# Adding the squares' row to each pair of PSUM banks by two 64-row products

## The chip, the cores and the metric

The kernel runs on one core of one Trainium2 chip. The metric is the device time of one execution in microseconds (us). TensorE (PE in the profile) multiplies matrices, VectorE (DVE), ScalarE (ACT) and GpSimd (POOL) compute and move data between SBUF (128 partitions) and PSUM (eight banks of 128 x 512 f32), and SyncE (SP) issues most DMAs.

## The reference

Four graph layers are added one after the other to x (4096 x 128), with a dense adjacency matrix adj (4096 x 4096). The change touches the fourth alone. Cut to what matters:

```python
z = leaky_relu(_lap_mul(A, x) @ W1 + b1, negative_slope=0.1)
sq = jnp.sum(z * z, axis=-1)
d2 = jnp.maximum(sq[:, None] + sq[None, :] - 2.0 * (z @ z.T), 0.0)
S = jnp.exp(-jnp.sqrt(d2 + 1e-10) / 2.0)
S = jnp.where(ranks < 4, S, 0.0)        # ranks of S in each row, largest first
out = _lap_mul(S + A, x) @ W2 + b2
```

Each node thus looks for its four nearest nodes among all 4096, and these four add to its row of the last product with A.

## The kernel before, in words

Before the distances the kernel sweeps twelve times over halves of adj or its transpose (line 1322), each tile split into a rounded part and a rest in fp32r. Then comes the stage that the change touches.

**Distances.** The 4096 x 4096 matrix z z^T - sq/2 is made in 32 blocks of 128 rows (k), each in four pairs of PSUM banks (c), 1024 columns to a pair. `distances(k, c)` issues eight products of 128 x 512 for a pair: for each of the two banks three with a rounded part and a rest of z (lines 1248 to 1250) and a fourth (line 1251) that adds -sq/2 to every row. The stationary operand of the fourth is `two_rows`, 128 x 128, all zero but for ones on partitions 0 and 32; its moving operand `sq_row` holds the rounded part of -sq/2 on partition 0 and the rest on partition 32. `sq_row` lies in the buffer `lo` and is filled by `spread_squares(h)` (line 464), two DMAs for each half h, issued by SP from `sq_part` (16 partitions x 128 values). The pairs (0, 0) and (0, 1) are issued early, ahead of the turning of the second half of z (line 1220); pair (0, 2) waits for the DMAs of half 1.

**Out of PSUM.** For each pair ACT (`leave`, line 737) scales by 2, subtracts the row's own square and writes 1024 values to `dist`, a ring of three buffers of 4096 columns. The block's first copy waits until the block three before it has been ranked (`ranked`). A pair of banks is used again when ACT has emptied it (`zz_out`); from block 4 on two pairs alternate.

**Ranking.** DVE (`rank`) finds the eight largest of 4096 (MAX8, line 1100) and their places (FIND_INDEX8, line 1102) for each block. Every fourth block, `invert` (line 1107) waits for a root by ACT (line 728), which stands in ACT's order behind the copies of the block after.

**Products laid between.** After block 10 and on, PE also computes the first 16 tiles of the last product with A (`whole`, line 1260, four f32 products of 128 x 512, that the trace shows as eight records), one after each block named in `AFTER`, 16 among blocks 10 to 31.

**Tail.** After the last block is ranked, ACT and POOL settle its weights, POOL scales the rows (line 1183), SP stores them, and POOL issues 128 indirect DMAs (line 1195), four for each block, that fetch the nearest rows; ACT weighs them (line 711), DVE adds them (lines 1086, 1088), PE adds them to the sum (line 1228). Beside it PE runs the other 48 tiles of line 1260. Buffers 2 and 3 of the tiles are one of the `dist` buffers, so tiles 18 and on are loaded only when all 32 blocks have been ranked. The end is the bias and the sum on DVE (lines 1071, 976) and the store of the result.

Of the kernel before, what the change touches and what calls it, by code (L numbers as in the profile page):

```python
# [9 lines left out]
F32 = mybir.dt.float32  # L10
F32R = mybir.dt.float32r
U32 = mybir.dt.uint32
ACT = mybir.ActivationFunctionType
# [5 lines left out]
HALF = N // 2  # L19
HK = NK // 2  # L20
BANK = 512
# [6 lines left out]
DISTS = 3  # L28
# [158 lines left out]
def graph_layers(nc, x, adj, adj_t, w_ball_t, b_ball, w_swish, b_swish, w_in, w_out, w_embed, b_embed,  # L187
# [14 lines left out]
    for s in (LAST, LAST + 1):  # L202
        for t in range(NK):
            if t not in KEPT[s - LAST]:
                n = len(last_no)
# [23 lines left out]
    with ExitStack() as ctx:  # L229
        def sb(name, shape, dt=F32):  # L230
            return ctx.enter_context(nc.sbuf_tensor(name, shape, dt))

        def sem(name):
            return ctx.enter_context(nc.semaphore(name))
# [24 lines left out]
        two_rows = sb("two_rows", [P, P], F32R)  # L259
        sq_part = sb("sq_part", [HK, 2, 2, P], F32R)  # L260
# [8 lines left out]
        sq_row = lo[:, :, :].rearrange("p a n -> p (a n)")  # L269
        dist = [operand[1][:, :, :].rearrange("p k f -> p (k f)"),  # L270
                work[:, :, :].rearrange("p a n -> p (a n)"),
                raw[:, 2:4, :].rearrange("p a n -> p (a n)")]
# [9 lines left out]
        def by_tile(ap):  # L282
            return ap.rearrange("p (k f) -> p k f", f=P)
# [8 lines left out]
        def nat(half):  # L292

            return by_tile(acc(half))
# [32 lines left out]
        setup_v, setup_a, setup_g = sem("setup_v"), sem("setup_a"), sem("setup_g")  # L327
        zt_done, zt_hi, zt_lo = sem("zt_done"), sem("zt_hi"), sem("zt_lo")
        sq_flat, sq_hi, sq_lo = sem("sq_flat"), sem("sq_hi"), sem("sq_lo")
        sq_in = [sem("sq_in0"), sem("sq_in1")]  # L330
        neg_done = sem("neg_done")
        zz_done = sem("zz_done")
# [73 lines left out]
        def pair_of(n):  # L406

            return n % 4 if n < 16 else 2 + n % 2

        def pair_before(n):  # L410

            return max((m for m in range(n) if pair_of(m) == pair_of(n)), default=None)

        def pair(n):

            return ps[:, 2 * pair_of(n):2 * pair_of(n) + 2, :]

        def by_half(ap):
            return ap.rearrange("p (h k) -> p h k", h=2)

        def half_cols(h):

            return slice(h * HALF, (h + 1) * HALF)
# [5 lines left out]
        def group_rows(g):  # L429

            return slice(GROUP * g, GROUP * g + GROUP)
# [9 lines left out]
        def _(sp):  # L441
# [16 lines left out]
            def spread_squares(h):  # L458

                sp.wait_ge(sq_hi, h + 1)  # L460
                sp.wait_ge(sq_lo, h + 1)
                sp.wait_ge(tile_done, lo_end[h] + 1)
                for part in range(2):
                    sp.dma_start(sq_row[32 * part:32 * part + 1, h * HALF:(h + 1) * HALF].bitcast(F32),
                                 sq_part[:, h, part, :].bitcast(F32)).then_inc(sq_in[h], 16)

            def load_last(s, t):

# [42 lines left out]
            for at_ in loads[:2]:  # L511
                load_last(*at_)
            spread_squares(0)
            spread_squares(1)
            for n, at_ in enumerate(loads[2:n_early + 2]):
                load_last(*at_)
# [23 lines left out]
        def _(act):  # L540
# [189 lines left out]
            def leave(k):  # L730

                for c in range(4):
                    n = 4 * k + c
                    act.wait_ge(zz_done, n + 1)
                    if c == 0 and k >= DISTS:
                        act.wait_ge(ranked, 2 * (k - DISTS + 1))
                    nc.scalar.activation(dist[k % DISTS][:, c * 2 * BANK:(c + 1) * 2 * BANK],  # L737
                                         pair(n).rearrange("p b n -> p (b n)"), ACT.Identity,
                                         bias=neg_sq[:, k:k + 1], scale=2.0).then_inc(zz_out, 1)

            def fold_out(e):
# [8 lines left out]
            for s, (mat, half, src, kind) in enumerate(SWEEPS):  # L750
                if s > LAST:
                    break
                if s == LAST:
# [6 lines left out]
                    for q in range(4):  # L760
                        wait(act, "v", s + 1, f"leaky{q}")
                        for k in range(q * QUARTER, (q + 1) * QUARTER):
                            ins = nc.scalar.activation(by_tile(yT)[:, k, :], z[:, HK + k, :], ACT.Square,
                                                       accum_out=z_sq[:, 1, k:k + 1])
# [34 lines left out]
            for k in range(NK):  # L799
                leave(k)  # L800
                g = k // GROUP - 1
                if g >= 0 and k % GROUP == 2:
                    weigh(g)
                if g >= 0 and k % GROUP == 3:
                    root(g)
# [10 lines left out]
        def _(dve):  # L816
# [329 lines left out]

            wait(dve, "a", LAST + 1, "z_sq")
            nc.vector.tensor_scalar(by_half(neg_sq[:, :]), z_sq[:, :, 0:HK], -1.0, None, ALU.mult).then_inc(neg_done, 1)
            for k in range(NK):
                rank(k)  # L1150
# [11 lines left out]
        @block.gpsimd  # L1162
        def _(pool):
            nc.gpsimd.memset(two_rows[:].bitcast(F32), 0.0).then_inc(setup_g, 1)
            nc.gpsimd.memset(eps[:], DIST_EPS).then_inc(setup_g, 1)
            pool.wait_ge(setup_g, 2)
            nc.gpsimd.memset(two_rows[0:1, :].bitcast(F32), 1.0).then_inc(setup_g, 1)
            nc.gpsimd.memset(two_rows[32:33, :].bitcast(F32), 1.0).then_inc(setup_g, 1)

            def settle(g):  # L1170

                b, k = g % 2, group_rows(g)
                pool.wait_ge(ga, len(GA) * g + GA.index("weight") + 1)
                nc.gpsimd.tensor_tensor(pairs[:, b, :, :], near_w[:, k, 0:2], near_w[:, k, 2:4], ALU.add).then_inc(gp, 1)  # L1174
                pool.wait_ge(gp, len(GP) * g + 1)
                nc.gpsimd.tensor_tensor(gs[:, b, 2, :], pairs[:, b, :, 0], pairs[:, b, :, 1], ALU.add).then_inc(gp, 1)
                pool.wait_ge(gp, len(GP) * g + 2)
                nc.gpsimd.tensor_tensor(gs[:, b, 0, :], gs[:, b, 2, :], deg[:, k], ALU.add).then_inc(gp, 1)
                pool.wait_ge(gv, g + 1)
                nc.gpsimd.tensor_tensor(gs[:, b, 2, :], dlast[:, k], droot[:, k], ALU.mult).then_inc(gp, 1)  # L1180
                pool.wait_ge(gp, len(GP) * g + 4)
                for r in range(GROUP):
                    ins = nc.gpsimd.tensor_scalar(operand[0][:, GROUP * g + r, :], operand[0][:, GROUP * g + r, :],
                                                  gs[:, b, 2, r:r + 1], None, ALU.mult)
                ins.then_inc(gp, 1)

            for g in range(NG):
                settle(g)
            for q in rows_out:
                pool.wait_ge(q, 16)  # L1190
            for k in range(NK):
                if k >= NEAR:
                    pool.wait_ge(near_done, 2 * (k - NEAR + 1))
                for t in range(TOPK):
                    nc.gpsimd.indirect_dma_start(near_rows[:, k % NEAR, t, :], None, rows_dram,  # L1195
                                                 bass.IndirectOffsetOnAxis(ap=top_at[:, k, t:t + 1], axis=0)
                                                 ).then_inc(fetched[k % NEAR], 16)
# [3 lines left out]
        def _(pe):  # L1201
# [21 lines left out]
            def near_quarter(e, q):  # L1223
# [5 lines left out]
                                           start=False, stop=True, skip_group_check=True)  # L1229
                steps.did(e, f"near{q}", ins)  # L1230

            def distances(k, c):

                n = 4 * k + c
                if n == 0:
                    pe.wait_ge(setup_g, 4)
                    pe.wait_ge(zt_lo, 1)
                    pe.wait_ge(sq_in[0], 32)
                if n == 2:
                    pe.wait_ge(zt_lo, len(ZT))  # L1240
                    pe.wait_ge(sq_lo, 2)
                    pe.wait_ge(sq_in[1], 32)
                if pair_before(n) is not None:
                    pe.wait_ge(zz_out, pair_before(n) + 1)
                z_hi, z_lo = (zT[:, part, k * P:(k + 1) * P] for part in range(2))
                for j in range(2):
                    cols, bank = slice((2 * c + j) * BANK, (2 * c + j + 1) * BANK), pair(n)[:, j, :]
                    nc.tensor.matmul(bank, z_lo, zT[:, 0, cols], start=True, stop=False)  # L1248
                    nc.tensor.matmul(bank, z_hi, zT[:, 1, cols], start=False, stop=False)  # L1249
                    nc.tensor.matmul(bank, z_hi, zT[:, 0, cols], start=False, stop=False)  # L1250
                    ins = nc.tensor.matmul(bank, two_rows[:], sq_row[:, cols], start=False, stop=True)  # L1251
                ins.then_inc(zz_done, 1)

            def whole(s, t):

# [27 lines left out]
            for h in range(2):  # L1283
                for q in range(4):
                    wait(pe, "a", 0, f"h_{q}{h}")
                    for k in range(q * QUARTER, (q + 1) * QUARTER):
                        ins = nc.tensor.transpose(nat(h)[:, k, :], rows[:, h * HK + k, :], weights["ident"][:])
                    steps.did(0, f"hT_{q}{h}", ins)
                for q in range(4):
                    wait(pe, "v", 0, f"hT_{q}{h}")  # L1290
                    for k in range(q * QUARTER, (q + 1) * QUARTER):
                        ins = nc.tensor.matmul(nat(h)[:, k, :], by_tile(work[:, h, :])[:, k, :], weights["ball"][:],
                                               start=True, stop=True)
# [41 lines left out]
            for q in range(4):  # L1335
                mix_quarter(LAST + 1, q)
            distances(0, 0)
            distances(0, 1)
            for q in range(4):
# [48 lines left out]
```

## Time and profile before

| what | value |
|---|---|
| median of 3 runs | 1739.96 us (1731.03, 1739.96, 1744.2) |
| the profiled execution: its time | 1734.91 us |
| its span | 1733.1 us |
| mean granted TensorE clock | 0.98 of full speed |
| DVE, PE, ACT, POOL busy over the span | 79%, 94%, 65%, 9% |

The span is from the first to the last instruction of the profiled execution; 1.8 us of its time lie outside it. Starts in the rows count from the start of the span. PEld is the load of a stationary operand. Matmuls are pipelined: one is listed for longer than the distance to the next one's start, so the pace of PE is read from starts. The granted clock is 1.00 at 2.4 GHz and 0.50 at 1.2 GHz.

### The profile page before, as it was taken

Reading aid. Unit: us, or ns where it says so; the run is one execution under the profiler, and the core shown is the slowest. Engines: PE = TensorE matmul, PEld = TensorE weight load, DVE = VectorE, ACT = ScalarE, POOL = GpSimd, SP = SyncE. Lnnn points to the kernel's source line nnn. Section 1 sums busy time; section 2 is a strip of 40 time slices with the busy share of each in tenths; the row PEclk is TensorE's granted clock in tenths of the full one; section 3 lists DMA queues with packets and bytes.
Section 4 is the critical chain, followed back from the end, with each engine's and each line's share of the span. In section 5 each row is a group of like instructions: output and inputs, shape, how many; then the busy total and the mean of one; then the engine's idle time right before and its main releaser. Section 6 shows DMA issues by size and latency. Waiting matters only on the chain.

```text
span 1733.1 us, 19442 instructions
## 1 busy us (share of the span) xinstructions
PE 1624.4 (94%) x6714; PEld 1204.0 (69%) x6714; DVE 1368.5 (79%) x1168; ACT 1125.3 (65%) x1301; POOL 150.2 (9%) x200
## 2 busy tenths in 40 slices
PE   2299999999999999999999999999899999989998
PEld 2178677677878777778777787877676777744454
DVE  7788888888888888888888889887699999861132
ACT  6677977776777778877777677766565555532222
POOL 0000000000000000000000000000000100017775
PEclk9599999999999999999999999999899999999999
DMA  5199796898989798999888897979101221249887
GB/s 187 54 352 385 276 371 257 314 340 333 352 300 376 285 382 311 366 329 379 326 326 332 313 370 262 383 275 336 71 1 31 73 73 55 79 141 372 314 305 232
DMA packets 76301, 460.02 MB, mean 265 GB/s; under 512 B 9344, under 2 KB 19008, under 8 KB 22080
## 3 DMA queue, kind: packets, MB, share of 16 engines
q1 hardware_dynamic: 72128, 450.62, 70.5%
q0 software_dynamic: 4096, 8.40, 1.5%
q8 instruction: 45, 0.74, 0.2%
q14 instruction: 32, 0.26, 0.0%
HBM read 454.75 MB, written 4.19 MB: 265 GB/s over the span
## 4 chain that ended last, share of the span: by engine, by line
PE 65%; DVE 13%; ACT 6%; POOL 6%; DMA 5%; issue 4%; SPq 0%; POOLq 0%; ACTq 0%; DVEq 0%
PE ps L1322 49%; POOL operand L1195 6%; DVE lo L881 4%; PE ps L1260 3%; PE ps L1248 3%; PE ps L1250 3%; PE ps L1209 2%; PE ps L1249 2%; DMA raw<-adj_t 2%; PE ps L1251 2%; DVE sm L1102 2%; DVE sm L1100 2%; ACT hi L650 2%; DMA operand<-rows,sm 1%; ACT operand L568 1%
## 5 line engine op out<-in xcount | busy, mean ns | idle before, releaser
L881 DVE TENSOR_TENSOR lo<-raw,hi 128x2048 fp32r<-128x2048 f32 x349 | 798.4, 2290 | 149.6 <-PE ps L1322 108.6
L1322 PE MATMUL ps<-hi,split_x 128*128 128x512 f32 x2928 | 728.9, 391 | 0.0
L1322 PEld LDWEIGHTS ps<-hi,split_x 128*128 128x128 f32 x2928 | 552.0, 189 | 119.9
L650 ACT CAST hi<-raw 128x2048 fp32r<-128x2048 f32 x230 | 437.7, 1913 | 161.5 <-DMA raw<-adj_t 142.5
L1322 PE MATMUL ps<-lo,split_x 128*128 128x512 f32 x1464 | 412.8, 404 | 68.2 <-DVE split_x L1130 45.4
L1322 PEld LDWEIGHTS ps<-lo,split_x 128*128 128x128 f32 x1464 | 259.3, 189 | 163.8 <-issue 56.8
L647 ACT ACTIVATE hi<-raw 128x2048 fp32r<-128x2048 f32 x123 | 235.7, 1917 | 66.8 <-DMA raw<-adj 35.4
L1260 PE MATMUL ps<-raw,operand 128*128 128x512 f32 x472 | 210.2, 600 | 4.6 <-DMA raw<-adj_t 4.6
L1260 PEld LDWEIGHTS ps<-raw,operand 128*128 128x128 f32 x472 | 90.1, 193 | 111.3 <-issue 107.0
L1195 POOL DMA_INDIRECT operand<-rows,sm x128 | 124.2, 971 | 42.1 <-issue 37.2
L1174 POOL TENSOR_TENSOR pairs<-near_w 128x8 f32<-128x8 f32 x8 | 1.6, 202 | 1441.5 <-ACT near_w L723 1441.5
L1086 DVE TENSOR_TENSOR operand<-operand 128x256 f32<-128x256 f32 x32 | 13.6, 426 | 141.8 <-ACT operand L711 136.9
L711 ACT ACTIVATE operand<-operand,near_w 128x128 f32<-128x128 f32 x128 | 40.9, 390 | 128.2 <-DMA operand<-rows,sm 128.2
L1248 PE MATMUL ps<-hi 128*128 128x512 f32 x256 | 108.7, 425 | 6.2 <-DMA lo<-sq_part 3.4
L1250 PE MATMUL ps<-hi 128*128 128x512 f32 x256 | 102.3, 400 | 0.0
L1249 PE MATMUL ps<-hi 128*128 128x512 f32 x256 | 101.2, 395 | 0.0
L1251 PE MATMUL ps<-lo,two_rows 128*128 128x512 f32 x256 | 100.3, 392 | 0.0
L737 ACT ACTIVATE operand<-ps,neg_sq 128x1024 f32<-128x1024 f32 x44 | 48.9, 1116 | 47.0 <-PE ps L1251 44.5
L737 ACT ACTIVATE work<-ps,neg_sq 128x1024 f32<-128x1024 f32 x44 | 48.7, 1114 | 44.5 <-PE ps L1251 44.4
L737 ACT ACTIVATE raw<-ps,neg_sq 128x1024 f32<-128x1024 f32 x40 | 44.6, 1116 | 40.0 <-PE ps L1251 39.9
L1130 DVE TENSOR_TENSOR split_x<-operand,split_x 128x512 fp32r<-128x512 f32 x96 | 65.7, 685 | 0.3
L1248 PEld LDWEIGHTS ps<-hi 128*128 128x128 f32 x256 | 48.6, 190 | 24.0 <-issue 7.3
(212 smaller groups left out, 1270.5 us busy)
## 6 DMA issues: line engine op xcount, KB each, us to landing
raw<-adj_t SPq DMA_DIRECT2D x354, 1024.0 KB, 5.1
raw<-adj SPq DMA_DIRECT2D x64, 1024.0 KB, 5.0
kept<-adj_t SPq DMA_DIRECT2D x5, 1024.0 KB, 7.5
rows<-operand SPq DMA_DIRECT2D x8, 256.0 KB, 5.8
operand<-rows,sm POOLq DMA_INDIRECT x128, 4.9
out<-res SPq DMA_DIRECT2D x8, 256.0 KB, 4.5
weight_ident<-eye SPq DMA_DIRECT2D x1, 64.0 KB, 7.3
weight_ball<-w_ball_t SPq DMA_DIRECT2D x1, 64.0 KB, 4.1
```

The source lines that it names most:

```text
L647: nc.scalar.activation(hi[:, n % HI, :], tile, ACT.Identity, accum_out=sums[:, half, bass.ds(t + BODY * i, 1)]).then_inc(hi_ready, 1)
L650: nc.scalar.copy(hi[:, n % HI, :], tile).then_inc(hi_ready, 1)
L737: nc.scalar.activation(dist[k % DISTS][:, c * 2 * BANK:(c + 1) * 2 * BANK], pair(n).rearrange("p b n -> p (b n)"), ACT.Identity, bias=neg_ ...
L881: nc.vector.tensor_tensor(lo[:, n % LO, :], loaded(s, t), hi[:, n_hi % HI, :].bitcast(F32), ALU.subtract).then_inc(lo_ready, 1)
L1130: nc.vector.tensor_tensor(split_x[:, n % 2, :, 1, :], operand[src][:, bass.ds(GROUP * g + BODY * i, GROUP), :], split_x[:, n % 2, :, 0, :] ...
L1195: nc.gpsimd.indirect_dma_start(near_rows[:, k % NEAR, t, :], None, rows_dram, bass.IndirectOffsetOnAxis(ap=top_at[:, k, t:t + 1], axis=0)) ...
L1248: nc.tensor.matmul(bank, z_lo, zT[:, 0, cols], start=True, stop=False)
L1249: nc.tensor.matmul(bank, z_hi, zT[:, 1, cols], start=False, stop=False)
L1250: nc.tensor.matmul(bank, z_hi, zT[:, 0, cols], start=False, stop=False)
L1251: ins = nc.tensor.matmul(bank, two_rows[:], sq_row[:, cols], start=False, stop=True)
L1260: ins = nc.tensor.matmul(ps[:, 4 * half + b, :], operand[src][:, t, :], loaded(s, t)[:, b * BANK:(b + 1) * BANK], start=(t == 0), stop=Tru ...
L1322: ins = nc.tensor.matmul(ps[:, 4 * half + b, :], w, tile[:, b * BANK:(b + 1) * BANK], start=(t == 0 and j == 0), stop=True, skip_group_che ...
```

## The change

The fourth product of both banks of a pair now comes after all six others, as two products on 64 partitions each: bank 0 takes partitions 0 to 63 of `two_rows` and `sq_row`, bank 1 takes partitions 64 to 127. `two_rows` has ones on partitions 0, 32, 64 and 96. For that the columns of the two banks of a pair lie 1024 apart (`pair_cols`), `sq_row` has the values for bank 0's columns on partitions 0 and 32 and those for bank 1's columns on 64 and 96, filled by four DMAs of 4 KB for each half in place of two of 8 KB, and ACT writes each pair to `dist` as two runs of 512 that are 1024 apart. The number of products stays eight to a pair; POOL has two more memsets in the setup. The diff, cut by the two waits' new counts:

```diff
+        def pair_cols(c, j):
+            start = c // 2 * HALF + j * 2 * BANK + c % 2 * BANK
+            return slice(start, start + BANK)
...
-                for part in range(2):
-                    sp.dma_start(sq_row[32 * part:32 * part + 1, h * HALF:(h + 1) * HALF].bitcast(F32),
-                                 sq_part[:, h, part, :].bitcast(F32)).then_inc(sq_in[h], 16)
+                for a in range(2):
+                    for part in range(2):
+                        row, col = 64 * a + 32 * part, h * HALF + a * 2 * BANK
+                        sp.dma_start(sq_row[row:row + 1, col:col + 2 * BANK].bitcast(F32),
+                                     sq_part[8 * a:8 * a + 8, h, part, :].bitcast(F32)).then_inc(sq_in[h], 16)
...
-                    nc.scalar.activation(dist[k % DISTS][:, c * 2 * BANK:(c + 1) * 2 * BANK],
-                                         pair(n).rearrange("p b n -> p (b n)"), ACT.Identity,
+                    to = dist[k % DISTS][:, half_cols(c // 2)].rearrange("p (j c n) -> p c j n", j=2, c=2)
+                    nc.scalar.activation(to[:, c % 2], pair(n), ACT.Identity,
                                          bias=neg_sq[:, k:k + 1], scale=2.0).then_inc(zz_out, 1)
...
-            nc.gpsimd.memset(two_rows[32:33, :].bitcast(F32), 1.0).then_inc(setup_g, 1)
+            for row in (32, 64, 96):
+                nc.gpsimd.memset(two_rows[row:row + 1, :].bitcast(F32), 1.0).then_inc(setup_g, 1)
...
+            def squares(c, banks):
+                for j in range(2):
+                    own = slice(64 * j, 64 * j + 64)
+                    ins = nc.tensor.matmul(banks[:, j, :], two_rows[own, :], sq_row[own, pair_cols(c, j)],
+                                           start=False, stop=True)
+                return ins
...
                 for j in range(2):
-                    cols, bank = slice((2 * c + j) * BANK, (2 * c + j + 1) * BANK), pair(n)[:, j, :]
+                    cols, bank = pair_cols(c, j), pair(n)[:, j, :]
                     nc.tensor.matmul(bank, z_lo, zT[:, 0, cols], start=True, stop=False)
                     nc.tensor.matmul(bank, z_hi, zT[:, 1, cols], start=False, stop=False)
                     nc.tensor.matmul(bank, z_hi, zT[:, 0, cols], start=False, stop=False)
-                    ins = nc.tensor.matmul(bank, two_rows[:], sq_row[:, cols], start=False, stop=True)
-                ins.then_inc(zz_done, 1)
+                squares(c, pair(n)).then_inc(zz_done, 1)
```

## Rows read from the trace of the kernel before

**Rows 1.** DVE in order of time: start us, us, engine, line, operation [idle before <- releaser]

```profile
1250.58 4.43 DVE L1100 MAX8 sm<-operand 128x8 f32<-128x4096 f32 x1 [9.93 <-ACT operand L737]
...
1259.45 4.41 DVE L1100 MAX8 sm<-work 128x8 f32<-128x4096 f32 x1
...
1460.11 0.18 DVE L1107 RECIPROCAL dlast<-gs 128x4 f32<-128x4 f32 x1 [3.39 <-ACT gs L728]
...
1537.95 4.40 DVE L1100 MAX8 sm<-work 128x8 f32<-128x4096 f32 x1
1542.38 0.09 DVE L1102 MATCH_VALUE_LOAD sm<-sm,work 128x8 f32 x1
1542.46 4.42 DVE L1102 FIND_INDEX8 sm<-sm,work 128x8 uint32<-128x4096 f32 x1
```

**Rows 2.** Who DVE waited for, 1251 to 1548 us: us in total, times, longest

```profile
DVE sm L1100 <- ACT operand L737: 11.0, 2, 9.9
DVE dlast L1107 <- ACT gs L728: 8.5, 4, 3.4
DVE sm L1100 <- ACT raw L737: 1.4, 2, 1.1
DVE sm L1100 <- ACT work L737: 0.4, 1, 0.4
```

**Rows 3.** PE in order of time, one pair of banks and a tile of line 1260

```profile
1484.78 0.40 PE L1248 MATMUL ps<-hi 128*128 128x512 f32 x1
1485.01 0.39 PE L1249 MATMUL ps<-hi 128*128 128x512 f32 x1
...
1485.47 0.39 PE L1251 MATMUL ps<-lo,two_rows 128*128 128x512 f32 x1
1485.70 0.40 PE L1248 MATMUL ps<-hi 128*128 128x512 f32 x1
...
1486.63 3.60 PE L1260 MATMUL ps<-raw,operand 128*128 128x512 f32 x8
```

**Rows 4.** Line 1251: duration ns min/median/max, first and last start

```profile
L1251 PEld LDWEIGHTS ps<-lo,two_rows x256: 187/188/330, 1230.3 to 1534.5; 128*128 128x128 f32 x128
L1251 PE MATMUL ps<-lo,two_rows x256: 389/389/628, 1230.5 to 1534.8; 128*128 128x512 f32 x128
```

**Rows 5.** The chain that ended last, from the second block bound by PE: start, us, what

```profile
1322.86 0.50 PE ps L1248
...
1326.83 3.43 PE ps L1260 x8
```

**Rows 6.** PE by line, 1323 to 1535 us: count | busy us, mean ns | idle before

```profile
L1248 PE MATMUL ps<-hi 128*128 128x512 f32 x172 | 74.3, 432 | 1.7 <-ACT work L737 1.7
L1260 PE MATMUL ps<-raw,operand 128*128 128x512 f32 x97 | 43.7, 592 | 0.0
L1260 PE MATMUL ps<-kept,operand 128*128 128x512 f32 x24 | 10.8, 592 | 0.0
```

**Rows 7.** The chain from the last pair to the ranking of its block

```profile
1534.92 0.24 PE ps L1251
1535.16 0.02 issue
1535.19 1.11 ACT work L737
```

**Rows 8.** The chain ahead of the first ranking

```profile
1240.63 0.50 SPq L464
...
1241.17 1.85 DMA lo<-sq_part
...
1243.15 0.77 PE ps L1248
```

**Rows 9.** Windows of 4 us: busy us (records) of PE, PEld, DVE, ACT, POOL; PEclk, DMA share, GB/s

```profile
1244.00:1248.00 4.00, 4.00 (x11) 3.03 (x11) 0.00 (x0) 1.06 (x1) 0.00 (x0) 0.50 0.00 0
1552.00:1556.00 4.00, 3.99 (x6) 1.78 (x7) 0.00 (x0) 0.00 (x0) 1.44 (x3) 0.58 0.83 266
```

**Rows 10.** ACT in order of time, two copies of a block bound by PE

```profile
1481.27 1.12 ACT L737 ACTIVATE raw<-ps,neg_sq 128x1024 f32<-128x1024 f32 x1 [4.16 <-PE ps L1251]
1483.12 1.12 ACT L737 ACTIVATE raw<-ps,neg_sq 128x1024 f32<-128x1024 f32 x1 [0.74 <-PE ps L1251]
```

**Rows 11.** The tail: PE's restart, POOL by line from 1552 us, DVE's last sums

```profile
1552.01 63.70 PE L1260 MATMUL ps<-raw,operand 128*128 128x512 f32 x144 [2.39 <-DMA raw<-adj_t]
...
L1195 POOL DMA_INDIRECT operand<-rows,sm x128 | 124.2, 971 | 42.1 <-issue 37.2 <-DMA rows<-operand 3.4 <-DVE kept L1088 0.9
...
1723.40 2.29 DVE L1071 TENSOR_TENSOR res<-res,bias_last 128x2048 f32<-128x2048 f32 x1
```

More of the change, by code:

```diff
@@ L1235, in distances @@
                 if n == 0:
-                    pe.wait_ge(setup_g, 4)
+                    pe.wait_ge(setup_g, 6)
                     pe.wait_ge(zt_lo, 1)
-                    pe.wait_ge(sq_in[0], 32)
+                    pe.wait_ge(sq_in[0], 64)
                 if n == 2:
@@ L1241, in distances @@
                     pe.wait_ge(sq_lo, 2)
-                    pe.wait_ge(sq_in[1], 32)
+                    pe.wait_ge(sq_in[1], 64)
                 if pair_before(n) is not None:
```

## The prediction

> **What bounds the kernel now.** I read the chain of waits first, to see which engine carries the stage of the distances, then DVE and PE in order of time there, then DVE's waits, and last the chain through the tail. The twelve sweeps before 1226 us hold none of the changed code, apart from two small memsets in the setup, and stay as they are.
>
> DVE ranks a block in 8.87 us: two blocks' first searches start 1250.58 and 1259.45 [rows 1]. 32 blocks are 32 x 8.86 = 283.5 us, yet the last search ends at 1542.46 + 4.42 = 1546.88, which is 296.3 us after the first began. Between them DVE waited 8.5 + 1.4 + 0.4 us and, of the 11.0 us, 11.0 - 9.93 = 1.1 us (the 9.93 stand ahead of the first ranking), in all 11.4 us; the rest is small [rows 1, 2]. All these waits come late, after 1415 us, as the one of 3.39 us at 1460 does, where PE has to put in `whole` beside the distances. The reader is to see that DVE has 11.4 us to lose and no more, however fast PE becomes.
>
> PE starts a product every 0.231 us (1484.78 to 1485.70 is four), so a pair takes 1.853 us and a block 7.41; a `whole` takes 3.43 us [rows 3, 5]. From block 10 on 16 wholes fall on 22 blocks: 7.41 + 16 / 22 x 3.43 = 9.91 us a block against DVE's 8.87. From 1322.86 on the chain runs over PE alone, but for a few of ACT's copies, to the last product of block 31, after which ACT is released at 1535.16 [rows 5, 7]. In that stretch of 212.3 us stand 172 / 2 = 86 pairs and 121 / 8 = 15 wholes [rows 6]; 86 x 1.853 + 15 x 3.43 = 210.8, which leaves 1.5 us of waits. The last ranking ends 11.7 us after PE (1546.88 - 1535.16).
>
> After it, the tail: POOL issues its 128 indirect DMAs back to back (124.2 us busy and 37.2 us of issue) until about 1719 us, and DVE's last sums start at 1723.40 [rows 11]. The tail starts with the end of the ranking and needs 1733.1 - 1546.9 = 186.2 us; PE's long run of tiles starts at 1552.01, 5.1 us after the same moment, released by loads that wait for the last ranking [rows 11]. So both of the tail's rivals for the bound hang on the same event, and what the ranking gains the end gains.
>
> **The change part by part.** *The products.* Six of a pair's eight stay: 6 x 0.2315 = 1.389 us. The two of 64 rows are as long as before, 0.2315 us, and if they run beside each other the second costs almost nothing: lower bound 0, upper bound 0.2315 (one after the other, as today). No row of the trace has a product on part of the array. I take 0 for the overlap, since the two use different partitions and different banks. The Trainium skill ("TensorE: Matmul & The Clock Gate", Part 3) has the second start some 4 ns behind the first; by it 0.004 us would be added to each pair.
>
> *Going over to 64 rows and back*, twice a pair. The trace has no such step either. From below it costs nothing: products of line 1260 (f32) follow those of the distances (fp32r) at their ordinary distance, 1486.63 being 0.23 us after the product before it [rows 3]. From above, PE is emptied and the next stationary operand is loaded only then: a product takes 0.389 us from start to end and a load 0.188 us [rows 4], so its successor starts after 0.577 in place of 0.2315, which is 0.346 us more each time, 0.69 a pair. I take 0.03 us each, near the lower end: the only change of the kind of product that the trace shows is free. With that a pair takes 1.389 + 0.2315 + 0.06 = 1.68 us, 0.17 less than before.
>
> *What that is worth.* 86 x 0.17 = 14.6 us come off PE's stretch, more than the 11.4 us that DVE can give: the ranking becomes the bound throughout, and it ends at 1546.9 - 11.4 = 1535.5. Any pair below about 1.853 - 11.4 / 86 = 1.72 us gives the same, so two switches may cost 0.10 us together. What is late next is DVE's own search. ACT's copy of 1.12 us [rows 10] stays under the pair's 1.68.
>
> *The copy's form.* ACT writes two runs of 512 in place of one of 1024. It has 0.74 us free in each pair [rows 10], which hides up to 0.5 us more; between 0 and 0.1 us more, and I take 0.
>
> *The squares' DMAs.* Each half has four issues in place of two. SP's two issues for half 1 begin at 1240.63 and the chain goes from there over the landing (1.85 us) to PE at 1243.15 [rows 8]. The first took 0.50 us, so two more are about +1.1 us on the path (bounds 0, if the smaller transfers land sooner, and 1.3). Half 0 is spread 7 us ahead of its use and stays hidden. The loads queued behind on SP go to tiles first used after block 10, tens of us later.
>
> *The first pairs.* Two pairs stand ahead of the turning of z, on the path: -2 x 0.17. Two more stand between the DMA and the first ranking, partly at half the clock (0.50 from 1244 to 1248 [rows 9]), where a product takes twice as long: together about -0.6. So the start of the ranking moves by 1.1 - 0.3 - 0.6 = +0.2 us, between -1 and +1.5.
>
> *The tail's restart.* PE now idles longer ahead of 1552 us, as it has caught up. The clock has fallen there already (0.58 in the first 4 us [rows 9]), so nothing is added; up to 1.7 us if a whole 4 us more went at half speed, and POOL's chain beside it would hide part of that. The memsets lie in the setup: 0.
>
> Sum: -11.4 + 0.2 = -11.2 us. Against the profiled execution's own 1734.91 us that is 1723.7 (span 1721.9). That execution lies 5.05 us under the median of the three runs, so I put the forecast at 1739.96 - 11.2 = **1728.8 us**.
>
> **The rivals.** *PE is drained at each switch, and loads wait too.* A pair then is 1.389 + 0.2315 + 2 x 0.346 = 2.31 us, 0.46 more than now, and the block's 9.25 us are above DVE's 8.87 from the first block: from the end of block 0's products (about 1249.4) 124 pairs x 2.31 + 15 x 3.43 = 338 us, PE ends at 1587.3, the ranking 11.7 later at 1599.0, +52.1; with some 3 us at the head (DMAs and four slower pairs) +55, **1795 us**. It decides from the point where two switches cost more than the 0.23 us that the overlap saves. For it speaks that PE works its order through a pipeline of 0.389 us; against it, that changes of type cost nothing. The Trainium skill ("TensorEngine Tiling (Array Packing)", Key Properties) says that changing the tiling mode drains TensorE; no row here shows it.
>
> *Drained, but half of it hidden.* If one of the two switches also exposes a load and the other only the product's remainder (0.389 - 0.2315 = 0.158), a pair costs 0.346 + 0.158 - 0.2315 = 0.27 us more: 86 x 0.27 = +23, and 2 at the head, **1765 us**.
>
> *Nearly nothing.* With only the remainder of a product paid at both switches, 2 x 0.158 - 0.2315 = +0.085 a pair, +7.3, and about 1.5 at the head: 1749. If the second product must wait until its own load, begun with the first product, is done, 0.188 replaces 0.2315 and a pair gains 0.04: -3.7 + 1, 1737. If the two do not run beside each other at all (the change doesn't do what it says), only the DMAs' 1.1 us stay: 1741. Together 1737 to 1749.
>
> **How the numbers follow.** The forecast gets 0.44; nearly nothing 0.29; half hidden 0.10; drained whole 0.17. About 1% (17.4 us) is what a measurement of this kernel can tell from no change. The ceiling of 11.4 us leaves faster by more than that to the spread of runs alone, 0.03 out of the forecast's share; slower is the last two cases, 0.27; the rest, 0.70, lies within. The range leaves out the whole drain (0.17) and 0.03 below: from 1728.8 - 8.9 (as far as the lowest of the three runs lies under their median) = 1720 to the half-hidden case with some room for its head, 1769. The forecast's own range is 1720 to 1737.
>
> **What would show it.** Right: the two products of 64 rows start within 0.02 us of each other; pair to pair 1.62 to 1.72 us where PE runs on end; DVE's waits on ACT between 1251 us and the last search fall from 11.4 us to under 1; the last search ends near 1535; from there to the end 186 us again; four issues on line 464 and PE's restart about 1 us later. Wrong: a product after a switch that starts 0.39 us or more behind the one before, with its load not begun ahead; blocks of over 8.87 us before block 10; the chain still on PE at 1500 us; or a tail longer than 188 us, with PE's tiles as its bound.

## The result and the profile after

The changed kernel's median is 1754.45 us (four runs, 1748.21 to 1758.26) beside 1735.64 us before (four runs, 1731.03 to 1744.2): a ratio of 1.0106, with a 95% interval of 1.0078 to 1.0134. I had forecast 1728.8 us, faster by 11.2 us. It became slower by about 18 us.

Line numbers after are higher: 1264 to 1266 are the three products with z (1248 to 1250 before), 1244 the two of 64 rows, 1275 the tiles (1260), 745 ACT's copy (737), 1107 and 1109 the two searches (1100, 1102), 471 the squares' DMAs (464). One pair, PE and its loads in order of time (start us, us, engine, line, operation [idle before <- releaser]), answers [rows 3]:

```profile
1480.80 0.39 PE L1265 MATMUL ps<-hi 128*128 128x512 f32 x1
1480.80 0.19 PEld L1266 LDWEIGHTS ps<-hi 128*128 128x128 f32 x1
1481.02 0.40 PE L1266 MATMUL ps<-hi 128*128 128x512 f32 x1
1481.35 0.18 PEld L1244 LDWEIGHTS ps<-lo,two_rows 64*128 64x128 f32 x2 [0.36 <-issue]
1481.35 0.51 PE L1244 MATMUL ps<-lo,two_rows 64*128 64x512 f32 x2
1481.78 0.19 PEld L1264 LDWEIGHTS ps<-hi 128*128 128x128 f32 x1 [0.25 <-issue]
1481.79 0.50 PE L1264 MATMUL ps<-hi 128*128 128x512 f32 x1
1481.89 0.19 PEld L1265 LDWEIGHTS ps<-hi 128*128 128x128 f32 x1
...
1482.12 0.40 PE L1265 MATMUL ps<-hi 128*128 128x512 f32 x1
...
1483.80 0.50 PE L1264 MATMUL ps<-hi 128*128 128x512 f32 x1
...
1485.83 3.70 PE L1275 MATMUL ps<-raw,operand 128*128 128x512 f32 x8
...
1497.34 2.84 PE L1275 MATMUL ps<-raw,operand 128*128 128x512 f32 x6
```

The two products of 64 rows do lie beside each other: the two together last 0.51 us; one by itself lasts 0.50 (third experiment). But a pair takes 1483.80 - 1481.79 = 2.01 us, and 2.02 as a mean over several, in place of 1.853. Three distances are too long. From the last product of 128 rows to the first of 64 it is 0.33 us in place of 0.23 (+0.10). From there to the next of 128 rows 0.44 (about +0.20). From that one to its successor again 0.33 (+0.10). Together a visit to 64 rows costs 0.40 us and the overlap gives back 0.23. The loads show why: that of the first full product starts with the product (1481.78), and so does that of the 64 rows, while in the unbroken run each load starts with the product before its own, as the load at 1480.80 does for the product at 1481.02.

Where the time went, by three marks in the two profiled executions (the last sweep's embedding products start, the first search starts, the last search ends):

| stretch | before | after |
|---|---|---|
| start of the embedding's products | 1226.11 | 1221.76 |
| from there to the first search | 24.47 | 25.34 |
| first search to the end of the last (the ranking) | 296.30 | 312.95 |
| from there to the end of the span | 186.2 | 186.3 |

The ranking took 16.65 us more and the stretch ahead of it 0.87. The sweeps, which hold nothing of the change, happened to be 4.35 us shorter in this execution; in the eight kernels profiled here their end lies anywhere from 1219.9 to 1230.4. That is why the two spans (1733.1 and 1746.4) are only 13.3 us apart. DVE's waits from 1251 to 1560 us (us in total, times, longest), which answer [rows 2]:

```profile
DVE dlast L1114 <- ACT gs L735: 16.4, 5, 4.1
DVE sm L1107 <- ACT operand L745: 14.8, 3, 10.5
DVE sm L1107 <- ACT raw L745: 3.7, 3, 2.6
DVE sm L1107 <- ACT work L745: 3.1, 4, 1.8
```

These are 38.0 us. Without the 10.5 us ahead of the first search, DVE waited 27.5 us in the ranking, where it had waited 11.4. The chain that ended last now runs over PE from its restart at 1240.49 on, with no wait of PE listed. These are pieces of it (start, us, what): a tile, the product behind it, the product behind the next visit to 64 rows, and the next tile:

```profile
1326.93 3.63 PE ps L1275 x8
1330.56 0.23 PE ps L1264
...
1332.38 0.43 PE ps L1264
...
1338.44 3.63 PE ps L1275 x8
```

A tile is listed with 3.63 us in place of the 3.43 of [rows 5], as it follows a visit to 64 rows. That is not a cost on top: the product behind the tile is then listed with 0.23 us, and with 0.43 where it follows the visit itself. From tile to tile, with a block between, it is 1497.34 - 1485.83 = 11.51 us, which is 3.43 + 4 x 2.02.

The ranking's growth comes from two stretches. The pair at which the chain of the kernel before goes over to PE for good, (10, 2), starts at 1322.86 before and at 1322.82 after; the last copy out of PSUM starts at 1548.36 after:

```profile
1322.86 0.50 PE L1248 MATMUL ps<-hi 128*128 128x512 f32 x1 [1.22 <-ACT work L737]
1323.20 0.39 PE L1249 MATMUL ps<-hi 128*128 128x512 f32 x1
...
1322.82 0.50 PE L1264 MATMUL ps<-hi 128*128 128x512 f32 x1
...
1548.36 1.11 ACT work L745
```

From that pair to the last copy the kernel before took 1535.19 - 1322.86 = 212.3 us [rows 7], the changed one 1548.36 - 1322.82 = 225.5: 13.2 us more, which is 86 pairs x 0.17 less the 1.5 us of waits that the prediction counted there. Up to it there is a second loss: the pair stood 72.3 us behind the start of the first search and now stands 75.7 us behind it, 3.4 more. A block of 7.41 us had let PE run ahead of DVE's 8.87 and wait; with 4 x 2.02 = 8.08 us a block PE never gets that far before block 10. The two add up to 16.6 us; the ranking grew by 16.65.

### The profile page after: what moved, and what is told of

It reads as the page before. It is cut to its first block, busy times and chain, and to the rows that moved or that the text cites. A ratio compares the mean times of both kernels' runs of the same rounds, so it can differ in the third digit from the quotient of the medians.

```text
span 1746.4 us, 19448 instructions
## 1 busy us (share of the span) xinstructions
PE 1641.6 (94%) x6714; PEld 1170.2 (67%) x6714; DVE 1369.0 (78%) x1168; ACT 1125.5 (64%) x1301; POOL 150.9 (9%) x202
## 4 chain that ended last, share of the span: by engine, by line
PE 73%; DVE 8%; POOL 7%; ACT 6%; issue 4%; DMA 2%; SPq 0%; POOLq 0%; ACTq 0%; DVEq 0%
PE ps L1337 53%; POOL operand L1203 6%; PE ps L1264 5%; PE ps L1266 3%; PE ps L1265 3%; PE ps L1275 3%; PE ps L1244 3%; DVE lo L888 3%; PE ps L1217 2%; ACT hi L657 1%; ACT operand L575 1%; DMA raw<-adj_t 1%; DVE sm L837 1%; DVE res L983 1%; DMA operand<-rows,sm 1%
## 5 line engine op out<-in xcount | busy, mean ns | idle before, releaser
L1264 PE MATMUL ps<-hi 128*128 128x512 f32 x256 | 119.1, 465 | 5.1 <-DMA lo<-sq_part 4.8
L1265 PE MATMUL ps<-hi 128*128 128x512 f32 x256 | 101.3, 396 | 0.0
L1266 PE MATMUL ps<-hi 128*128 128x512 f32 x256 | 101.3, 396 | 0.0
L745 ACT ACTIVATE operand<-ps,neg_sq 128x1024 f32<-128x1024 f32 x44 | 49.0, 1116 | 53.1 <-PE ps L1244 52.5
L745 ACT ACTIVATE raw<-ps,neg_sq 128x1024 f32<-128x1024 f32 x40 | 44.6, 1116 | 46.4 <-PE ps L1244 46.4
L1244 PE MATMUL ps<-lo,two_rows 64*128 64x512 f32 x256 | 64.4, 500 | 0.0
```

The source lines that it names most:

```text
L745: nc.scalar.activation(to[:, c % 2], pair(n), ACT.Identity, bias=neg_sq[:, k:k + 1], scale=2.0).then_inc(zz_out, 1)
L1244: ins = nc.tensor.matmul(banks[:, j, :], two_rows[own, :], sq_row[own, pair_cols(c, j)], start=False, stop=True)
```

## The experiments

Each kernel was timed in turns with the kernel before on one chip; its ratio to that kernel carries the 95% interval. My theory after the result: the overlap is real, and the time goes to entering and leaving the 64-row form, about 0.20 us each.

**All 128 rows, the rest of the change kept.**

```diff
-                        row, col = 64 * a + 32 * part, h * HALF + a * 2 * BANK
+                        row, col = 32 * part, h * HALF + a * 2 * BANK
...
-            for row in (32, 64, 96):
+            for row in (32,):
...
-                    own = slice(64 * j, 64 * j + 64)
-                    ins = nc.tensor.matmul(banks[:, j, :], two_rows[own, :], sq_row[own, pair_cols(c, j)],
+                    ins = nc.tensor.matmul(banks[:, j, :], two_rows[:], sq_row[:, pair_cols(c, j)],
```

> The whole change but for the 64-row form: the columns 1024 apart, four DMAs a half, ACT's copy in two runs, both squares' products at the end of the pair, yet each on all 128 rows with the ones on partitions 0 and 32. Theory (going over to 64 rows and back costs about 0.20 us each): a pair takes 1.853 us again, the ranking (first search's start to the last one's end) 296.3 us as before in place of 312.95, and the ratio to the kernel before is 1.0005, the DMAs' 0.9 us. Rival (the order of the products, the DMAs or ACT's copy in two runs costs the time): a pair stays near 2.02 us, the ranking near 313, ratio 1.010.

Measured: ratio 1.0001 (0.9987 to 1.0015), ranking 296.08 us. The order of the products, the columns 1024 apart, the four DMAs and ACT's copy in two runs cost nothing that this can tell. The whole loss hangs on the 64-row form.

**Both 64-row products on the same partitions.**

```diff
-                    own = slice(64 * j, 64 * j + 64)
-                    ins = nc.tensor.matmul(banks[:, j, :], two_rows[own, :], sq_row[own, pair_cols(c, j)],
+                    ins = nc.tensor.matmul(banks[:, j, :], two_rows[0:64, :], sq_row[0:64, pair_cols(c, j)],
```

The second bank then gets values that are not its squares.

> The change, with both 64-row products on partitions 0 to 63 (the second bank then adds values that are not its squares). Theory (the two run beside each other, which saves 0.23 us a pair): here they must follow each other 0.23 us apart, a pair takes 2.25 us, more than DVE's 8.87 us a block allows (9.0) from the first block on, the ranking takes about 344 us, ratio about 1.029. Rival (they do not overlap in the change either, and their starts in the trace mislead): a pair stays at 2.02 us, ratio 1.010.

Measured: ratio 1.0284 (1.0259 to 1.0308), ranking 343.81 us. PE in order of time:

```profile
1481.90 0.73 PE L1243 MATMUL ps<-lo,two_rows 64*128 64x512 f32 x2
1482.57 0.50 PE L1263 MATMUL ps<-hi 128*128 128x512 f32 x1
...
1484.15 0.73 PE L1243 MATMUL ps<-lo,two_rows 64*128 64x512 f32 x2
```

The two now last 0.73 us together, 0.22 more than in the change, and a pair 2.25 us. So on different halves they do run beside each other, and that is worth 0.23 us a pair, as I had taken it.

**Two visits to a pair.**

```diff
-                    cols, bank = pair_cols(c, j), pair(n)[:, j, :]
+                    cols, bank, own = pair_cols(c, j), pair(n)[:, j, :], slice(64 * j, 64 * j + 64)
...
                     nc.tensor.matmul(bank, z_hi, zT[:, 0, cols], start=False, stop=False)
-                squares(c, pair(n)).then_inc(zz_done, 1)
+                    ins = nc.tensor.matmul(bank, two_rows[own, :], sq_row[own, cols], start=False, stop=True)
+                ins.then_inc(zz_done, 1)
```

> The change, with each 64-row product right behind its own bank's three, so that every pair goes over to 64 rows and back twice and nothing overlaps. Theory (0.40 us for there and back): a pair takes 8 x 0.2315 + 0.80 = 2.65 us, the ranking 124 x 2.65 + 15 x 3.63 + 10.7 = 394 us, ratio about 1.057. Rival (the cost comes once a pair, with the end of its group and its signal to ACT): a pair takes 1.853 + 0.40 = 2.25 us, ratio about 1.029.

Measured: ratio 1.0658 (1.0602 to 1.0714), ranking 407.54 us. PE in order of time:

```profile
1479.68 0.40 PE L1266 MATMUL ps<-hi 128*128 128x512 f32 x1
1480.01 0.50 PE L1267 MATMUL ps<-lo,two_rows 64*128 64x512 f32 x1
1480.44 0.50 PE L1264 MATMUL ps<-hi 128*128 128x512 f32 x1
1480.78 0.40 PE L1265 MATMUL ps<-hi 128*128 128x512 f32 x1
1481.01 0.39 PE L1266 MATMUL ps<-hi 128*128 128x512 f32 x1
1481.33 0.50 PE L1267 MATMUL ps<-lo,two_rows 64*128 64x512 f32 x1
```

One bank takes 1481.33 - 1480.01 = 1.32 us, two 2.65: each visit again pays its 0.40 us, also with a single product in it. The cost belongs to the visit. The ranking is 13.5 us longer than the 394 expected, and the expectation had 3 us too much in it, as it took each tile at 3.63 us. The windows (busy us of PE, PEld, DVE, ACT, POOL; granted clock, DMA share, GB/s) show where, and below them the starts of two banks in a row:

```profile
1260.00:1280.00 20.00, 20.00 (x36) 9.77 (x36) 10.52 (x4) 4.46 (x4) 0.00 (x0) 0.50 0.00 0
1280.00:1300.00 20.00, 20.00 (x41) 9.75 (x41) 10.42 (x4) 5.58 (x5) 0.00 (x0) 0.60 0.00 0
1300.00:1350.00 50.00, 50.00 (x153) 25.29 (x152) 37.87 (x14) 24.46 (x25) 2.41 (x7) 1.00 0.00 0
...
1262.09 0.79 PE L1264 MATMUL ps<-hi 128*128 128x512 f32 x1
...
1264.38 0.79 PE L1264 MATMUL ps<-hi 128*128 128x512 f32 x1
```

The clock stayed at half until about 1296 us, though PE's column says busy throughout: 36 products in 20 us, and at the full clock 153 in 50. A bank took about 2.30 us there and a pair 4.60 in place of 2.65; over the first nine pairs of the ranking that is some 18 us. In the change, with one visit to a pair, it was full from 1244 us on.

**No squares at all.** The kernel leaves out the term -sq/2 of every column.

```diff
-                    nc.tensor.matmul(bank, z_hi, zT[:, 0, cols], start=False, stop=False)
-                squares(c, pair(n)).then_inc(zz_done, 1)
+                    ins = nc.tensor.matmul(bank, z_hi, zT[:, 0, cols], start=False, stop=True)
+                ins.then_inc(zz_done, 1)
```

> The change without the squares' products (left out: the term -sq/2 of every column). Theory (DVE gives 11.4 us at most, whatever PE gains): a pair takes 1.389 us, the ranking 284.9 us, DVE's waits on ACT inside it under 1 us, the tail unchanged at 186 us, ratio 0.994. Rival (the tail's PE work, restarting cold after a longer idle, or the longer idle itself gives part back): the ranking falls to 285 us but the tail grows by 1.7 us or more, ratio 0.995 to 1.000.

Measured: ratio 0.9948 (0.9931 to 0.9964), ranking 283.97 us, tail 186.6. DVE waited for nothing between the first and the last search. The ceiling stands, at 12.3 us where I had counted 11.4. Most of the rest goes with the eight waits: without a wait DVE's next instruction starts about 0.09 us before the listed end of a search, as at 1525.75 behind a search that ends at 1521.42 + 4.42 = 1525.84, and each wait costs that too. The tail took 186.6 us beside 186.2, so nothing to speak of is given back there. This kernel also shows a load left bare, where PE had waited for ACT:

```profile
1481.24 0.39 PE L1266 MATMUL ps<-hi 128*128 128x512 f32 x1
1482.75 0.50 PE L1264 MATMUL ps<-hi 128*128 128x512 f32 x1 [1.12 <-ACT work L745]
1483.09 0.40 PE L1265 MATMUL ps<-hi 128*128 128x512 f32 x1
```

The product after a wait is listed with 0.50 us and its successor starts 0.34 later, the same pattern as after a visit. So 0.10 to 0.11 us is what a bare load costs by these rows, and with the two bare loads of a visit it leaves 0.10 us for each of the two changes of form. On the way in this is the 0.33 us between two starts where it is 0.23 otherwise.

**One visit for two pairs.** If the visit is what costs, it should be shared. The even pair keeps its squares at its end, and the odd pair opens its banks with its own, right behind them:

```diff
-                    nc.tensor.matmul(bank, z_lo, zT[:, 0, cols], start=True, stop=False)
+                    nc.tensor.matmul(bank, z_lo, zT[:, 0, cols], start=n % 2 == 0, stop=False)
...
-                    nc.tensor.matmul(bank, z_hi, zT[:, 0, cols], start=False, stop=False)
-                squares(c, pair(n)).then_inc(zz_done, 1)
+                    ins = nc.tensor.matmul(bank, z_hi, zT[:, 0, cols], start=False, stop=n % 2 == 1)
+                if n % 2 == 1:
+                    ins.then_inc(zz_done, 1)
+                    return
+                squares(n).then_inc(zz_done, 1)
+                free(n + 1)
+                squares(n + 1)
```

Here `free(n)` is the wait for the pair's banks, which an odd pair no longer makes at its own start. `squares(n)` opens the banks of an odd pair (`start`) and closes those of an even one (`stop`).

> The squares of an even and the following odd pair next to each other: the even pair's six products, its two of 64 rows, the odd pair's two of 64 rows (which open its banks), the odd pair's six. So 64 rows are visited once in two pairs. Theory (a visit costs 0.40 us whatever it holds): two pairs take 14 x 0.2315 + 0.40 = 3.64 us, 1.82 each, tiles of line 1260 stay at 3.43 us, the ranking 296.3 - 86 x 0.033 = 293.5 us, and with 0.9 us for the DMAs the ratio is 0.999. Rival (each pair of 64-row products pays): two pairs take 4.0 us, ratio 1.010. A further one: an odd pair's banks come free too late, PE waits on ACT inside the visit, and the gain is lost.

Measured: ratio 0.9994 (0.9980 to 1.0009), ranking 293.38 us. The four last 0.73 us together, in the same two steps as a pair's two on the same rows:

```profile
1485.54 0.73 PE L1245 MATMUL ps<-lo,two_rows 64*128 64x512 f32 x4
1486.21 0.50 PE L1270 MATMUL ps<-hi 128*128 128x512 f32 x1
```

Two tiles with a block between start at 1401.60 and 1412.29, 10.69 us apart, which leaves (10.69 - 3.43) / 4 = 1.82 us for a pair, as expected. The change's loss is gone by halving its visits.

**Four products of 32 rows beside each other.** The same order, with each of the four on its own 32 partitions. `two_rows` has ones on the first two partitions of each 32, where the two parts of the row now lie; the row is spread by two DMAs a half as before the change, and the columns and ACT's copy are in their old order. Against the version above, cut to the DMAs, the ones and the products:

```diff
-                for a in range(2):
-                    for part in range(2):
-                        row, col = 64 * a + 32 * part, h * HALF + a * 2 * BANK
-                        sp.dma_start(sq_row[row:row + 1, col:col + 2 * BANK].bitcast(F32),
-                                     sq_part[8 * a:8 * a + 8, h, part, :].bitcast(F32)).then_inc(sq_in[h], 16)
+                for part in range(2):
+                    sp.dma_start(sq_row[part:P:32, h * BANK:(h + 1) * BANK].bitcast(F32),
+                                 sq_part[:, h, part, :].bitcast(F32)).then_inc(sq_in[h], 16)
...
+                nc.gpsimd.memset(two_rows[row:row + 2, :].bitcast(F32), 1.0).then_inc(setup_g, 1)
...
-                    own = slice(64 * j, 64 * j + 64)
-                    ins = nc.tensor.matmul(banks[:, j, :], two_rows[own, :], sq_row[own, pair_cols(c, j)],
+                    own = slice(32 * (2 * (c % 2) + j), 32 * (2 * (c % 2) + j) + 32)
+                    ins = nc.tensor.matmul(banks[:, j, :], two_rows[own, :], sq_row[own, c // 2 * BANK:(c // 2 + 1) * BANK],
```

> As the run with two pairs' squares next to each other, but the four products on 32 rows each, all four beside each other, the two parts on neighbouring partitions of each 32, and the row spread by two DMAs a half as before the change, in the columns' old order. Theory: two pairs take 13 x 0.2315 + 0.40 = 3.41 us, 1.705 each, under the 1.72 at which DVE is the bound throughout; the ranking 284 to 286 us, its waits on ACT under 1.5 us, ratio 0.994. Rival (only two run beside each other): 3.64 us, ratio 0.998. Rival (the wait for the odd pair's banks inside the visit costs what is gained): the ranking stays at 290 or more.

Measured: ratio 0.9930 (0.9905 to 0.9954), median 1723.68 us beside 1733.74: 0.7% faster than the kernel before, and faster than the change. The ranking took 286.01 us. PE in order of time:

```profile
1486.52 0.40 PE L1269 MATMUL ps<-hi 128*128 128x512 f32 x1
1486.85 0.51 PE L1242 MATMUL ps<-lo,two_rows 32*128 32x512 f32 x4
1487.29 0.50 PE L1267 MATMUL ps<-hi 128*128 128x512 f32 x1
```

And whom DVE waited for from 1251 to 1560 us:

```profile
DVE sm L1105 <- ACT operand L742: 9.3, 1, 9.3
DVE dlast L1112 <- ACT gs L733: 5.5, 3, 3.7
```

Four products take the 0.51 us that two took, and the visit's price is the same (0.33 in, 0.44 to the next). What is left of DVE's waits inside the ranking is 5.5 - 3.7 = 1.8 us. The next step for this stage is in DVE's searches and no longer in PE.

A version without any change of form, with every product of the distances on 64 rows, was not tried.

## Why the prediction was wrong

**The bound and the ceiling: right.** DVE had 11.4 us to lose by my count [rows 1, 2]; the kernel without squares lost it 12.3.

**The overlap: right.** I took 0 for the second product; it is 0 within the 0.01 us that the rows tell, and 0.23 us when it is taken away. By the Trainium skill ("TensorE: Matmul & The Clock Gate", Part 3) the second starts 4 ns behind the first, which by my estimate would add 0.5 us over 128 pairs; the records here, 0.51 against 0.50 us, do not speak against it.

**Going over to 64 rows and back: the step that failed.** I put it at 0.03 us each; it is 0.20. The mechanism was that of the first rival, PE emptied and the next load late, as far as rows can show it: a pause of 0.10 us in which no product starts, and a load that does not start ahead. The Trainium skill ("TensorEngine Tiling (Array Packing)", Key Properties) has this rule, that a change of tiling mode drains TensorE; by the rows after and the run with two visits, the trace agrees.

I chose the lower end because a change from fp32r to f32 is free [rows 3]. That was the wrong neighbour. Between those products the load of the tile still starts 0.23 us ahead of the product at 1486.63 [rows 3], and behind a visit it starts with it, at 1485.82 for the tile at 1485.83. The first line is of the kernel before, the second of the changed one:

```profile
1486.40 0.41 PEld L1260 LDWEIGHTS ps<-raw,operand 128*128 128x128 f32 x2
1485.82 0.30 PEld L1275 LDWEIGHTS ps<-raw,operand 128*128 128x128 f32 x2 [0.25 <-issue]
```

The rival in its turn was sized too large, at 0.346 us each, as its two terms came from durations [rows 4]. The load's 0.188 us costs 0.10 to 0.11 when bare, and the product's remainder of 0.158 us costs 0.10. So the listed durations were more than what either step cost. The price of a bare load could be had from the kernel before, at each place where PE had waited for ACT: in the chain I had even shown such a product, at 1322.86 with 0.50 us [rows 5] in place of the usual 0.40, and its successor starts at 1323.20, 0.34 us later.

**The sum of a pair** then is 1.389 + 0.2315 + 0.40 = 2.02 us, not 1.68: it lies between my cases "nearly nothing" (+0.085) and "half hidden" (+0.27), at +0.17. With my own 86 pairs that is +14.6 us, or +13.1 without the 1.5 us of waits that go. The other 3.4 us I had in neither of these cases: both count pairs only from 1322.86 on, as if DVE still held PE back until then, and at 8.08 us a block, though that is under DVE's 8.87, PE is on the chain from its restart.

**The DMAs and the head.** I had +1.1 us (at most 1.3) for two more issues. The path from SP's first issue to PE took 1240.49 - 1236.56 = 3.93 us in place of 2.52, so +1.4, just above my bound: SP's four issues take 2.67 us where the two took 1.14. The clock gave some of it back, being full about 3 us after PE's restart where it had been half for 5 us before. The head grew by 0.87 us, for which I had +0.2 with a range to 1.5.

**ACT's copy and the tail: right.** The copy's median is 1117 ns where it was 1116, and the tail is 186.3 us as against 186.2.

**The range** (1720 to 1769) held 1754.45, by its part for the rivals, and in part by luck, as none of them had this price or this stretch; the sign of the forecast was wrong. That slower by more than 1% got 0.27 and faster by as much only 0.03 was the more useful statement: the ceiling had said that little could be won and much lost.

## What to carry to other kernels

Products on part of the array are worth it only when a visit is full enough to pay for its two changes of form: here about 0.40 us a visit against 0.23 us saved for each product laid beside another, so two do not pay and four do. Gather them across neighbouring accumulation groups by ending one group and opening the next with them. And where a step isn't in the trace, look for a row in which its parts happen bare (a load after a wait), rather than bound it by durations or by the change of form that is nearest in name.

## What the runs showed of the hardware

- A visit to products of 64 or 32 rows costs 0.40 us in fp32r at the full clock, the same with one, two or four products in it (0.33 us in, 0.43 or 0.44 to the next product, 0.33 or 0.34 to the one after).
- Four products of 32 rows by 512 columns into four banks took 0.51 us together, as long as two of 64 rows. Two products of 64 rows on the same partitions took 0.73 us, and so did four on two halves.
- A product whose load has not started ahead, behind a wait of PE, has its successor 0.34 us behind it in place of 0.23 (1482.75 to 1483.09), though a load is listed with 0.188 us.
- With two visits to a pair the granted clock stayed at 0.50 from PE's restart at about 1243 us to about 1296 us, though PE's records fill that stretch, and was full afterwards at the same order of products. The mean granted clock of this kernel's four executions was 0.963 to 0.976, lowest in the slowest, and that of the kernel before beside them 0.978 to 0.982. The kernel with both products on the same partitions had 0.50 from PE's restart at 1247.21 to about 1262.7 us, 15.5 us, where the kernel before had it for 5 us and the change for 3. What let the clock rise was not looked into. Its row at the rise:

```profile
1260.00:1264.00 4.00, 4.00 (x12) 2.42 (x11) 3.97 (x3) 1.25 (x2) 0.00 (x0) 0.64 0.01 4
```
